# Level weights of a gated slot attention: six levels in 64-column tiles placed by ScalarE, three of eight products on VectorE

## The chip, the cores and the metric

The kernel is one program on the 8 cores of one Trainium2 chip. Each core has a matrix engine (TensorE, PE in the profile; its weight loads are PEld), VectorE (DVE), ScalarE (ACT), GpSimd (POOL) and SyncE (SP), which only issues DMAs here. A core computes one of four batch elements; two cores share each element and differ only in which half of the tokens they store. Nothing is passed between cores. The metric is the device time of the slowest core in microseconds (us).

## The reference

The input `x` is 4 batches of 256 tokens with 256 features. Three blocks follow each other, each with a residual and a layer norm: a gated slot attention, four experts picked by token id, and a top-2 mixture of six experts of width 176. The attention, with 16 heads of width 128 and 128 slots, is where the change lies:

```python
q = short_conv(h @ Wq, cq); k = short_conv(h @ Wk, ck)       # 4 taps over time, then silu
v = short_conv(h @ Wv, cv); w = l2norm(short_conv(h @ Ww, cv))
g = log_sigmoid(h @ Wf1 @ Wf2); beta = sigmoid(h @ Wb)
def step(carry, xs):                                          # over the 256 tokens
    gt = exp(g_t); bw = b_t[:, :, None] * w_t
    Sk = Sk * gt[:, :, None, :] + k_t[..., :, None] * bw[:, :, None, :]
    Sv = Sv * gt[..., None] + bw[..., None] * v_t[:, :, None, :]
    a = softmax(einsum('bhd,bhdm->bhm', q_t, Sk) * SCALE)
    o_t = einsum('bhm,bhmd->bhd', a, Sv)
o = o * rsqrt(mean(o * o) + EPS) * norm_w * sigmoid(h @ Wg1 @ Wg2 + bg2); return o @ Wo
```

The scan is computed without a loop over tokens. The output is `o_t = sum_s W[s,t] v_s`, with the weight `W[s,t] = sum_m bw[s,m] * decay_m(s..t) * a[t,m]` for s <= t. The diagonal s = t needs no decay (level 0). All other pairs are split into levels 1 to 8: level l pairs a token s in the left half with a token t in the right half of the same block of 2^l tokens. There the decay is a suffix product of s times a prefix product of t, so one matmul of decayed `bw` (stationary) with decayed probabilities (moving) gives all weights of the level. Pairs of levels 1 to 6 lie inside diagonal squares of 64 by 64 tokens, those of level 7 between the two halves of 128 tokens, those of level 8 between two blocks of 128.

## The kernel before

Four passes over head groups (`body(h, ...)`, h = 0 to 3) handle 4 heads each; a tile of one group is 128 partitions by `N` = 1024 columns (4 heads x 256 tokens), or `HALF` = 512 for the right halves of a level. The order on every engine is the order in which the code is written, and counted semaphores tie the engines together. Each group goes through these stages:

- the logits, level by level, into which the projections of the next group are woven: 12 "pieces" (`pe_piece`, L522 and L526). Pieces 0 to 7 are the four convolved projections, each of which ACT scales by a first tap (L885) and DVE by three more (`dve_taps`, L1129); pieces 8 to 11 are the two low-rank gates, of which ACT takes a sigmoid (L899, L903). The pieces share the two PSUM banks `j0` and `j1`. Piece 8 waits until DVE has finished the taps of piece 6, piece 9 until those of piece 7 are done, pieces 10 and 11 for the sigmoids of 8 and 9;
- the softmax: ACT takes exponentials (L1064) of transposed logits; PE transposes the probabilities back (L715) into the banks `m0` and `m1`, from where DVE (L1246) and ACT (L1067) copy one half each to `a_t`;
- the weights: PE makes level 0 from `bw_t` and `a_t` (L724, banks `s0` and `s1`) and then the eight levels in the order `W_ORDER`, k = 1 to 8, alternating between the banks `t0` and `t1`. The moving operand of each level, the decayed probabilities `ap_t`, is a product that POOL makes (L1505), into a ring of `APS` = 3 buffers. DVE puts each result into its places of the square `wd_t` with a predicated copy under a byte mask (L1268, L1280). ACT copies level 8 to `wx_t` (L1073);
- `w_norms` (L562, banks `m0`, `m1`) and `diagonal` (L562, banks `s0`, `s1`) of the next group, sums over the slots with a stationary matrix of ones; ACT takes logarithms and exponentials of the former (L927, L932);
- the outputs (L776, L779) from `wd_t`, `wx_t` and the values, then their norm, a transpose (L795), the gate, and the product with Wo (L611).

After the fourth group come the two expert blocks. Before the first group starts, a table of masks is loaded as f32 (`og_t`) and POOL spreads it to bytes (`spread_mask`, L1425). SP loads the weights of the mixture (`w_mix`, 2259 KB) into `wts` once the projections of the last group are through.

Of the kernel before, what the change touches and what calls it, by code (L numbers as in the profile page):

```python
# [92 lines left out]
M_RIGHT = HALF // NBLK  # L93
M_DIAG = (LEVELS - 1) * HALF
M_BLOCK = (LEVELS - 1) * M_RIGHT + P
M_COLS = M_DIAG + N

# [23 lines left out]
def build(nc, a):  # L121
# [409 lines left out]
    def _(pe):  # L531
# [93 lines left out]
        def body(h, par, n, last, ahead):  # L625
# [100 lines left out]
            mm.then_inc(w_d, 1)
            piece(2 * T_G)

            for k, l in enumerate(W_ORDER, 1):
# [8 lines left out]
                if l == 1:  # L738
                    mm = sum_slots(out[:, :], ap)
                    mm.then_inc(w_d, 1)  # L740
                    continue

                if l in (LEVELS - 2, LEVELS - 1):
                    u = 1 << (l - 1)
# [857 lines left out]
```

## Time and profile before

| | |
|---|---|
| median of 3 runs | 318.68 us (318.65 to 318.87) |
| the profiled execution | 319.08 us |
| its span on core 0, the slowest | 317.0 us (other cores 313.0 to 315.9) |
| PE busy | 292.3 us, 92% |
| DVE, ACT, POOL busy | 221.8, 190.9, 159.9 us |
| head groups 0 to 3: first output matmul at | 94.98, 155.18, 217.23, 265.12 us |

The span is the time from the first to the last instruction on a core; 2.08 us of the profiled execution lie around it. In rows of a timeline "x16" counts matmul records: an f32 matmul leaves two of them, a transpose one. In square brackets stands how long the engine had been idle before, and for whom it waited. A duration includes the flow of the last result out of the array, so the next row can begin before a row ends, and the pace is read from the starts. A line number is one of the kernel before; the kernel after has other numbers.

### The profile page before, as it was taken

The numbers are of one execution on the slowest core, as the hardware profiler recorded it, in microseconds if no ns is written. First come the engines' busy times: TensorE is split into PE (matmuls) and PEld (weight loads), VectorE is DVE, ScalarE is ACT, GpSimd is POOL, SyncE is SP. The second block draws the span as 40 slices with busy tenths as digits, with TensorE's granted clock in tenths as the row PEclk, the third lists the DMA queues.
The fourth block names the chain that finished last, engine by engine and source line by source line (L and its number), as shares of the span: only waits on it lengthen the run. The fifth ranks groups of instructions, "written<-read, shape, count | busy, mean of one in ns | idle before, by whom it ended". The sixth has DMA issues, their size and how long they took to land. (4 is left out here: it accounts for less than half of the span.)

```text
span 317.0 us, 5456 instructions; the slowest of 8 cores (313.0 to 317.0 us)
## 1 busy us (share of the span) xinstructions
PE 292.3 (92%) x1984; PEld 255.5 (81%) x1984; DVE 221.8 (70%) x440; ACT 190.9 (60%) x340; POOL 159.9 (50%) x140
## 2 busy tenths in 40 slices
PE   6999899999988999999899999989988898999694
PEld 5786688988957899897789998968978787878593
DVE  1486798989838898895669989956745654644462
ACT  1388989859667884596487837955964302223150
POOL 0024299555557983184778741657997470000000
PEclk9999999999999999999999999999999799999769
DMA  6949851201013211021041000037410000000000
GB/s 160 319 101 276 238 126 47 64 32 67 35 33 69 66 69 66 15 86 33 2 105 30 0 3 0 2 93 217 128 72 2 0 2 2 0 0 0 2 1 17
DMA packets 6250, 20.46 MB, mean 65 GB/s; under 512 B 832, under 2 KB 1232, under 8 KB 5968
## 3 DMA queue, kind: packets, MB, share of 16 engines
q1 hardware_dynamic: 6224, 20.12, 22.2%
q8 instruction: 16, 0.26, 0.3%
q14 instruction: 10, 0.08, 0.1%
HBM read 19.97 MB, written 0.15 MB: 63 GB/s over the span
## 5 line engine op out<-in xcount | busy, mean ns | idle before, releaser
L1129 DVE SCALAR_TENSOR_TENSOR pre<-j,taps_t,pre 128x255 f32<-128x255 f32 (+2 forms) x192 | 78.0, 474 | 14.7 <-ACT pre L885 14.7
L522 PE MATMUL j<-x_t,wts 128*128 128x256 f32 x256 | 62.6, 389 | 4.3 <-DVE pre L1129 2.4
L522 PEld LDWEIGHTS j<-x_t,wts 128*128 128x128 f32 x256 | 47.6, 194 | 14.1 <-issue 8.6
L1505 POOL TENSOR_TENSOR ap_t<-a_t,lev 128x512 f32<-128x512 f32 x28 | 36.2, 1312 | 40.6 <-ACT a_t L1067 24.9
L1485 POOL TENSOR_TENSOR s_t<-s_t,tm_t 128x512 f32<-128x512 f32 x28 | 36.0, 1284 | 21.3 <-DVE tm_t L1213 21.2
L885 ACT ACTIVATE pre<-j,taps_t 128x256 f32<-128x256 f32 x64 | 26.7, 470 | 23.3 <-PE j L522 23.3
L1280 DVE COPY_PREDICATED wd_t<-msk,t 128x512 f32<-128x512 uint8 (+1 forms) x28 | 25.0, 892 | 16.8 <-PE t L562 7.9
L752 PEld LDWEIGHTS t<-ap_t,lev 128*128 128x128 f32 x256 | 29.9, 192 | 1.9 <-issue 1.5
L752 PE MATMUL t<-ap_t,lev 128*128 128x64 f32 x256 | 29.9, 274 | 1.2 <-DVE wd_t L1280 1.2
L681 PE MATMUL s<-am_t,rt_t 128*128 128x128 f32 x224 | 29.9, 278 | 1.2 <-DVE am_t L1200 0.5
L681 PEld LDWEIGHTS s<-am_t,rt_t 128*128 128x128 f32 x224 | 27.2, 192 | 2.2 <-DVE am_t L1196 1.1
L1213 DVE TENSOR_TENSOR tm_t<-s,lev 128x512 f32<-128x512 f32 x28 | 19.4, 692 | 12.9 <-PE s L681 12.9
L1518 POOL TENSOR_TENSOR sm<-sm 128x2 f32<-128x2 f32 (+1 forms) x3 | 2.0, 656 | 50.2 <-DVE sm L1331 50.2
L645 PEld LDWEIGHTS m<-pre,ap_t 128*128 128x128 f32 x192 | 24.6, 191 | 1.2 <-ACT ap_t L948 0.2
L645 PE MATMUL m<-pre,ap_t 128*128 128x128 f32 x192 | 25.4, 275 | 0.0
L1462 POOL TENSOR_TENSOR lev<-lev 128x512 f32<-128x512 f32 x20 | 24.6, 1232 | 0.0
L1454 POOL TENSOR_TENSOR lev<-lev 128x512 f32<-128x512 f32 x20 | 22.7, 1135 | 0.8 <-ACT lev L997 0.8
L1025 ACT ACTIVATE rt_t<-t 128x512 f32<-128x512 f32 x28 | 16.4, 585 | 10.0 <-PE t L661 10.0
L997 ACT ACTIVATE lev<-lev 128x1024 f32<-128x1024 f32 x20 | 21.6, 1079 | 0.0
L1033 ACT ACTIVATE a_t<-lev 128x512 f32<-128x512 f32 x24 | 15.3, 638 | 5.1 <-POOL lev L1462 3.9
L948 ACT ACTIVATE ap_t<-pre 128x512 f32<-128x512 f32 x24 | 15.1, 631 | 4.8 <-PE m L645 4.8
L1196 DVE TENSOR_TENSOR am_t<-m,cst 128x512 f32<-128x512 f32 x24 | 16.4, 685 | 1.0 <-PE m L645 1.0
(187 smaller groups left out, 552.4 us busy)
## 6 DMA issues: line engine op xcount, KB each, us to landing
wts<-in_w_proj SPq DMA_DIRECT2D x16, 512.0 KB, 4.3
wts<-in_w_mix SPq DMA_DIRECT2D x1, 2259.0 KB, 10.3
wts<-in_w_low SPq DMA_DIRECT2D x8, 256.0 KB, 4.0
beta_b<-beta_scratch SPq DMA_DIRECT2D x4, 512.0 KB, 6.1
wo_t<-in_w_o SPq DMA_DIRECT2D x4, 512.0 KB, 5.3
pre<-in_w_ctx SPq DMA_DIRECT2D x1, 1024.0 KB, 7.0
cst<-in_consts SPq DMA_DIRECT2D x1, 576.0 KB, 10.7
og_t<-in_masks SPq DMA_DIRECT2D x1, 288.0 KB, 10.9
```

Source lines behind the costliest of these rows:

```text
L522: mm = nc.tensor.matmul(out, wts[:, o:o + P], x_t[:, c * T:(c + 1) * T], start=(c == 0), stop=(c == DC - 1))
L645: mm = nc.tensor.matmul(out[:, b * P:(b + 1) * P], left_stationary(keys, kl_t, b, l), right_of_batch(queries, b, l), start=True, stop=True)
L681: mm = nc.tensor.matmul(out[:, b * P:(b + 1) * P], buf(rt_t, l)[:, b * P:(b + 1) * P], buf(am_t, l)[:, b * P:(b + 1) * P], start=True, sto ...
L752: mm = nc.tensor.matmul(out[:, i * w2:(i + 1) * w2], q_of(par, l)[:, i * P:(i + 1) * P], ap[:, i * w2:(i + 1) * w2], start=True, stop=True)
L885: nc.scalar.activation(pt(par, which)[:, s * T:(s + 1) * T], J[i % 2][:, j * T:(j + 1) * T], ACT.Copy, scale=tap_col(h, s, which, TAPS - 1 ...
L997: nc.scalar.activation(kept_pair(l, u), kept_pair(l - 1, u), ACT.Copy).then_inc(kpt, 1)
L1129: nc.vector.scalar_tensor_tensor(y[:, n:T], J[i % 2][:, j * T:(j + 1) * T - n], tap_col(h, s, which, TAPS - 1 - n), y[:, n:T], ALU.mult, A ...
L1280: nc.vector.copy_predicated(right(wd_t[rows, :], l), compact(msk[rows, (l - 1) * HALF:l * HALF], l), compact(TP[k % 2][rows, :], l)).then_ ...
L1454: nc.gpsimd.tensor_tensor(halves(p_of(par, l), u)[:, :, 1, :], hp[:, :, 1, :], hp[:, :, 0, u - 1:u].to_broadcast([P, N // (2 * u), u]), AL ...
L1462: nc.gpsimd.tensor_tensor(halves(q_of(par, l), u)[:, :, 0, :], halves(qv, u)[:, :, 0, :], hp[:, :, 1, u - 1:u].to_broadcast([P, N // (2 * ...
L1485: nc.gpsimd.tensor_tensor(dst, dst, src, ALU.add).then_inc(sas, 1)
L1505: nc.gpsimd.tensor_tensor(compact(ap_t[:, k % APS * HALF:(k % APS + 1) * HALF], l), right(a_t[:, :], l), factor, ALU.mult).then_inc(aps, 1)
```

## The change

- Level 0 and levels 1 to 6 are computed in squares of 64 by 64: `near_tiles` issues for each of the 8 blocks of 128 tokens two matmuls, one with output partitions 0 to 63 and one with 64 to 127. Level 0 has 64 stationary and 64 moving columns per matmul, a level 64 and 32. Level 1 no longer goes through a stationary of ones but through `bw_t`, and its moving factor is the gate itself instead of `bwg_t`. Level 7 takes its 64 stationary columns as before; level 8 is unchanged. The banks are now those in `WB`.
- DVE writes levels 0 to 6 to a compact `ws_t` of 512 columns: level 0 by a multiplication with a 64 by 64 identity, the others by predicated copies of 256 elements per partition instead of 512. ACT copies the two rows of squares from `ws_t` to `wd_t`, and level 7 from its bank to `wd_t`, ahead of its copy to `wx_t`.
- The order of levels is 3, 2, 5, 4, 6, 1, 7, 8. The products of the 1st, 3rd and 5th of them (levels 3, 5, 6) are made by DVE, each as two instructions of 256 elements per partition that read `m0` and `m1`; POOL makes the other five. The ring of `ap_t` has 6 buffers.
- PE gets two small matmuls (`keep_warm(2)`) ahead of level 0 and waits there for both halves of `a_t` at once; `w_norms` waits for DVE's products, as they read its banks; the second half of `diagonal` waits for the copy to `wx_t`.
- ACT waits for `w_norms` before it loads the table for logarithms, not after.
- The masks come from DRAM as bytes, ready to use; POOL spreads none.
- SP loads `w_mix` after the outputs of group 2 instead of before.

```diff
-W_ORDER = (2, 3, 4, 5, 1, 6, 7, 8)
+W_ORDER = (3, 2, 5, 4, 6, 1, 7, 8)
+W_SMALL = 6
+TS = 64
-APS = 3
+APS = 6
+AP_VECTOR = (1, 3, 5)
+    WB = [SP_[0], SP_[1], TP[0], TP[1], SP_[0], SP_[1], TP[0], TP[1], SP_[1]]
@@ SP
-        sp.dma_start(og_t[:, 0:M_BLOCK], a["masks"]).then_inc(d_msk, 16)
+        sp.dma_start(msk[:, :], a["masks"]).then_inc(d_msk, 16)
             if h == G - 2:
                 sp.wait_ge(proj, PIECES * G)
                 sp.wait_ge(sgd, 4 * G)
+                sp.wait_ge(o_d, 2 * (G - 1))
                 sp.dma_start(wts[:, 0:X_COLS], a["w_mix"]).then_inc(d_tail[2], 16)
@@ PE, diagonal
             for half in range(2):
+                if half and h > 0:
+                    pe.wait_ge(wxs, h)
@@ PE, the weights
-            for half in range(2):
-                pe.wait_ge(ats[half], h + 1)
-                for i in range(4 * half, 4 * half + 4):
-                    mm = nc.tensor.matmul(SP_[half][:, i % 4 * P:(i % 4 + 1) * P], bw_t[:, i * P:(i + 1) * P],
-                                          a_t[:, i * P:(i + 1) * P], start=True, stop=True)
-            mm.then_inc(w_d, 1)
+            def near_tiles(bank, stationary, moving, width):
+                for i in range(NBLK):
+                    for q in range(P // TS):
+                        n = i * (P // TS) + q
+                        mm = nc.tensor.matmul(bank[q * TS:(q + 1) * TS, i * width:(i + 1) * width],
+                                              stationary[:, n * TS:(n + 1) * TS], moving[:, n * width:(n + 1) * width],
+                                              start=True, stop=True)
+                return mm
+
+            keep_warm(2, out=WB[0])
+            pe.wait_ge(ats[0], h + 1)
+            pe.wait_ge(ats[1], h + 1)
+            near_tiles(WB[0], bw_t, a_t, TS).then_inc(w_d, 1)
             piece(2 * T_G)
 
             for k, l in enumerate(W_ORDER, 1):
-                pe.wait_ge(aps, 8 * h + k)
-                if k <= 2:
+                if k in AP_VECTOR:
+                    pe.wait_ge(apv, vector_products(h, k))
+                else:
+                    pe.wait_ge(aps, pool_products(h, k))
+                if k in (2, 3):
                     pe.wait_ge(mxs, 2 * h + 2)
-                else:
-                    pe.wait_ge(wps, 8 * h + k - 1)
-                out = TP[k % 2]
+                elif 4 <= k <= 7:
+                    pe.wait_ge(wsl, 7 * h + k - 3)
+                elif k == 8:
+                    pe.wait_ge(wsl, 7 * h + 6)
+                out = WB[k]
+                if l <= W_SMALL:
+                    mm = near_tiles(out, q_of(par, l), ap, TS // 2)
...
                     piece(2 * T_S + 1)
                     if not last:
+                        pe.wait_ge(apv, vector_products(h, 8))
                         w_norms(h + 1)
-            pe.wait_ge(wps, 8 * h + 8)
+            pe.wait_ge(wps, 2 * (h + 1))
+            pe.wait_ge(w7s, h + 1)
             pe.wait_ge(wxs, h + 1)
@@ ACT
+            act.wait_ge(wsl, 7 * h + 7)
+            for q in range(P // TS):
+                rows = slice(q * TS, (q + 1) * TS)
+                nc.scalar.activation(tiles(wd_t[rows, :], P)[:, :, q * TS:(q + 1) * TS],
+                                     tiles(ws_t[rows, :], TS), ACT.Copy).then_inc(wps, 1)
+            act.wait_ge(w_d, 9 * h + 8)
+            nc.scalar.activation(wd_t[0:P // 2, :].rearrange("p (i t) -> p i t", t=P)[:, :, P // 2:P],
+                                 WB[7][0:P // 2, :].rearrange("p (i t) -> p i t", t=P // 2), ACT.Copy).then_inc(w7s, 1)
             act.wait_ge(w_d, 9 * h + 9)
-            nc.scalar.activation(wx_t[:, :], TP[LEVELS % 2][:, :], ACT.Copy).then_inc(wxs, 1)
+            nc.scalar.activation(wx_t[:, :], WB[8][:, :], ACT.Copy).then_inc(wxs, 1)
@@ DVE
+            def scaled_probs(k, half):
+                l = W_ORDER[k - 1]
...
+                ap = nc.vector.tensor_tensor(compact(ap_t[:, o:o + HALF // 2], l), right(MP[half][:, :], l),
+                                             p_right(par, l)[:, half * n:(half + 1) * n, :], ALU.mult)
+                if half:
+                    ap.then_inc(apv, 1)
             nc.vector.tensor_copy(a_t[:, 0:HC], MP[0][:, :]).then_inc(ats[0], 1)
+            scaled_probs(AP_VECTOR[0], 0)
+            dve.wait_ge(ats[1], h + 1)
+            scaled_probs(AP_VECTOR[0], 1)
             if not last:
                 dve_taps(dve, h + 1, nxt, CONV_PIECES - 2, range(2, TAPS))
+            for k in AP_VECTOR[1:]:
+                scaled_probs(k, 0)
+                scaled_probs(k, 1)
+            if not last:
                 dve_taps(dve, h + 1, nxt, CONV_PIECES - 1)
+            nc.vector.tensor_tensor(tiles(ws_t[:, :], TS), tiles(WB[0][:, 0:NBLK * TS], TS),
+                                    diag_mask.unsqueeze(1).to_broadcast([P, NBLK, TS]), ALU.mult).then_inc(wsl, 1)
-                nc.vector.copy_predicated(right(wd_t[rows, :], l), compact(msk[rows, (l - 1) * HALF:l * HALF], l),
-                                          compact(TP[k % 2][rows, :], l)).then_inc(wps, 1)
+                nc.vector.copy_predicated(right(ws_t[:, :], l), compact(msk[:, (l - 1) * TR:l * TR], l),
+                                          compact(WB[k][:, 0:TR], l)).then_inc(wsl, 1)
@@ POOL
             for k, l in enumerate(W_ORDER, 1):
+                if k in AP_VECTOR:
+                    continue
```

On PE, in the weight stage of groups 0 to 2, this stood before (t is a bank of the levels, s one of level 0, j one of the pieces):

```order
L715 MATMUL m1<-cst,am_t 128x128 x4
L724 MATMUL s0<-a_t,bw_t 128x128 x4
L724 MATMUL s1<-a_t,bw_t 128x128 x4
L526 MATMUL j0<-f1_t,wts 128x256 x2
L752 MATMUL t1<-ap_t,lev 128x64 x8
L526 MATMUL j1<-f1_t,wts 128x256 x2
L752 MATMUL t0<-ap_t,lev 128x64 x8
L752 MATMUL t1<-ap_t,lev 128x64 x8
L752 MATMUL t0<-ap_t,lev 128x64 x8
```

and this stands at the same place now:

```order
L735 MATMUL m1<-cst,am_t 128x128 x4
L553 MATMUL s0<-cst 128x128 x2
L745 MATMUL s0<-a_t,bw_t 64x64 x16
L544 MATMUL j0<-f1_t,wts 128x256 x2
L745 MATMUL s1<-ap_t,lev 64x32 x16
L544 MATMUL j1<-f1_t,wts 128x256 x2
L745 MATMUL t0<-ap_t,lev 64x32 x16
L745 MATMUL t1<-ap_t,lev 64x32 x16
L745 MATMUL s0<-ap_t,lev 64x32 x16
```

The pieces stand where they stood; two matmuls are new ahead of level 0, and each of the others has become twice as many with half the columns.

On DVE, the stretch from its copy of the probabilities (to `a_t`) to the sum over the exponentials, before:

```order
L1246 COPY a_t<-m0 128x512
L1129 SCALAR_TENSOR_TENSOR pre<-j0,taps_t,pre 128x254 x2
L1129 SCALAR_TENSOR_TENSOR pre<-j0,taps_t,pre 128x253 x2
L1129 SCALAR_TENSOR_TENSOR pre<-j1,taps_t,pre 128x255 x2
L1129 SCALAR_TENSOR_TENSOR pre<-j1,taps_t,pre 128x254 x2
L1129 SCALAR_TENSOR_TENSOR pre<-j1,taps_t,pre 128x253 x2
L1260 TENSOR_REDUCE sm<-am_t 128x8
```

and now:

```order
L1289 COPY a_t<-m0 128x512
L1254 TENSOR_TENSOR ap_t<-m0,lev 128x256
L1254 TENSOR_TENSOR ap_t<-m1,lev 128x256
L1162 SCALAR_TENSOR_TENSOR pre<-j0,taps_t,pre 128x254 x2
L1162 SCALAR_TENSOR_TENSOR pre<-j0,taps_t,pre 128x253 x2
L1254 TENSOR_TENSOR ap_t<-m0,lev 128x256
L1254 TENSOR_TENSOR ap_t<-m1,lev 128x256
L1254 TENSOR_TENSOR ap_t<-m0,lev 128x256
L1254 TENSOR_TENSOR ap_t<-m1,lev 128x256
L1162 SCALAR_TENSOR_TENSOR pre<-j1,taps_t,pre 128x255 x2
L1162 SCALAR_TENSOR_TENSOR pre<-j1,taps_t,pre 128x254 x2
```

Two products stand ahead of the last taps of piece 6 (from `j0`) and four more ahead of the taps of piece 7 (from `j1`).

On ACT, from the sigmoids of the last piece on, now (the kernel before has neither of the rows that write `wd_t`):

```order
L927 ACTIVATE pre<-j1,taps_t 128x256 x2
L949 ACT_TABLE_LOAD
L951 ACTIVATE rt_t<-m0,sm 128x512
L951 ACTIVATE rt_t<-m1,sm 128x512
L1100 ACTIVATE wd_t<-ws_t 64x8x64 x2
L1103 ACTIVATE wd_t<-t1 64x8x64
L1106 ACTIVATE wx_t<-s1 128x512
```

Three copies now stand ahead of the copy to `wx_t`.

## Rows read from the trace of the kernel before

**Rows 1.** The page: span, and busy time by engine.

```profile
span 317.0 us, 5456 instructions; the slowest of 8 cores (313.0 to 317.0 us)
PE 292.3 (92%) x1984; PEld 255.5 (81%) x1984; DVE 221.8 (70%) x440; ACT 190.9 (60%) x340; POOL 159.9 (50%) x140
```

**Rows 2.** Timeline of PE, group 1: start, duration, engine, line, operands, records, [idle before].

```profile
134.07 2.02 PE L724 MATMUL s<-a_t,bw_t 128*128 128x128 f32 x16
135.93 1.03 PE L526 MATMUL j<-f_t,wts 128*128 128x256 f32 x4
136.79 1.89 PE L752 MATMUL t<-ap_t,lev 128*128 128x64 f32 x16
138.52 1.08 PE L526 MATMUL j<-f_t,wts 128*128 128x256 f32 x4
...
141.74 3.76 PE L752 MATMUL t<-ap_t,lev 128*128 128x64 f32 x32 [0.41 <-DVE wd_t L1280]
...
149.79 0.70 PE L747 MATMUL t<-ap_t,lev 128*32 128x32 f32 x32
151.41 1.12 PE L747 MATMUL t<-ap_t,lev 128*64 128x64 f32 x16 [0.93 <-DVE wd_t L1280]
152.46 1.16 PE L756 MATMUL t<-ap_t,lev 128*128 128x128 f32 x8
153.46 1.88 PE L562 MATMUL s<-tm_t,ones_f 128*128 128x512 f32 x4
155.18 0.61 PE L776 MATMUL m<-vc_t,wd_t 128*128 128x128 f32 x4
```

**Rows 3.** Timeline of DVE in group 1.

```profile
133.23 0.69 DVE L1246 COPY a_t<-m 128x512 f32<-128x512 f32 x1 [0.21 <-PE m L715]
133.84 4.03 DVE L1129 SCALAR_TENSOR_TENSOR pre<-j,taps_t,pre 128x254 f32<-128x254 f32 x10
137.79 1.21 DVE L1260 TENSOR_REDUCE sm<-am_t 128x8 f32<-128x1024 f32 x1
138.91 1.34 DVE L1268 COPY_PREDICATED wd_t<-msk,s 128x512 f32<-128x512 uint8 x2
```

**Rows 4.** Timeline of ACT in group 1.

```profile
134.08 0.60 ACT L1067 ACTIVATE a_t<-m 128x512 f32<-128x512 f32 x1 [0.42 <-PE m L715]
...
149.47 1.27 ACT L927 ACTIVATE rt_t<-m,sm 128x512 f32<-128x512 f32 x2
153.66 0.60 ACT L1073 ACTIVATE wx_t<-t 128x512 f32<-128x512 f32 x1 [2.92 <-PE t L756]
```

**Rows 5.** Timeline of POOL in group 1: its first four products.

```profile
134.82 5.24 POOL L1505 TENSOR_TENSOR ap_t<-a_t,lev 128x512 f32<-128x512 f32 x4 [6.53 <-ACT a_t L1067]
```

**Rows 6.** Groups by line and form, ACT and DVE: count | busy us, mean ns.

```profile
L1014 ACT ACTIVATE lev<-bw_t 128x512 f32<-128x512 f32 x4 | 2.7, 678 | 0.0
...
L1340 DVE TENSOR_TENSOR tm_t<-m,pre 128x256 f32<-128x256 f32 x2 | 0.9, 426 | 2.3 <-PE m L828 2.3
```

**Rows 7.** Timeline of DVE, group 3: a predicated copy to every second pair of elements.

```profile
254.40 1.31 DVE L1280 COPY_PREDICATED wd_t<-msk,t 128x512 f32<-128x512 uint8 x1 [0.41 <-PE t L752]
```

**Rows 8.** Timeline of PE in group 3.

```profile
247.02 2.04 PE L715 MATMUL m<-cst,am_t 128*128 128x128 f32 x8 [1.04 <-ACT am_t L1064]
248.91 3.65 PE L724 MATMUL s<-a_t,bw_t 128*128 128x128 f32 x16
...
265.12 0.68 PE L776 MATMUL m<-vc_t,wd_t 128*128 128x128 f32 x4 [0.78 <-ACT wx_t L1073]
```

**Rows 9.** Windows: stretch, length, busy us of PE, PEld, DVE, ACT, POOL, granted clock.

```profile
244.90:249.00 4.10, 3.04 (x17) 2.07 (x17) 2.72 (x8) 2.47 (x9) 0.00 (x0) 1.00 0.00 0
249.00:252.40 3.40, 3.40 (x17) 3.40 (x17) 1.98 (x3) 0.60 (x1) 2.56 (x2) 0.50 0.00 0
```

**Rows 10.** Timeline of SP: the load of the mixture's weights.

```profile
210.29 0.33 SPq L487 DMA_DIRECT2D wts<-in_w_mix  x1
```

**Rows 11.** DMA issues: queue, count, KB each, us from issue to landing.

```profile
wts<-in_w_mix SPq DMA_DIRECT2D x1, 2259.0 KB, 10.3
```

More of the change, by code:

```diff
@@ L61, with pool_products, vector_products @@
 L2_EPS = 1e-6
-APS = 3
+APS = 6
+AP_VECTOR = (1, 3, 5)
+def pool_products(h, k):
+    return (8 - len(AP_VECTOR)) * h + sum(j not in AP_VECTOR for j in range(1, k + 1))
+def vector_products(h, k):
+    return len(AP_VECTOR) * h + sum(j in AP_VECTOR for j in range(1, k + 1))
 HALF_ORDER = (1, 0)
@@ L83 @@
 C_CM = C_ONE + P
-C_COLS = C_CM + (LEVELS - 1) * P
+C_DG = C_CM + (LEVELS - 1) * P
+C_COLS = C_DG + TS
 S_F1 = 0
@@ L90 @@
 S_COLS = S_B + DC * H
[L93 to L96, printed above, removed]
+TR = NBLK * TS // 2
+M_COLS = W_SMALL * TR
 X_W1 = 0
@@ L736, in body @@
                 ap = ap_t[:, k % APS * HALF:(k % APS + 1) * HALF]
                 w2 = HALF // NBLK
[L738 to L744, printed above, removed]
-                    for i in range(NBLK):
-                        for o in range(0, w2, u):
-                            mm = nc.tensor.matmul(out[2 * o:2 * o + u, i * w2 + o:i * w2 + o + u],
-                                                  q_of(par, l)[:, i * P + 2 * o:i * P + 2 * o + u],
-                                                  ap[:, i * w2 + o:i * w2 + o + u], start=True, stop=True)
-                elif l < LEVELS:
-                    for i in range(NBLK):
-                        mm = nc.tensor.matmul(out[:, i * w2:(i + 1) * w2], q_of(par, l)[:, i * P:(i + 1) * P],
+                if l <= W_SMALL:
+                    mm = near_tiles(out, q_of(par, l), ap, TS // 2)
+                elif l == 7:
+                    for i in range(NBLK):
+                        mm = nc.tensor.matmul(out[0:w2, i * w2:(i + 1) * w2], q_of(par, l)[:, i * P:i * P + w2],
@@ L1260, in body @@
             nc.vector.tensor_reduce(zs, a_n[:, :].rearrange("p (i m) -> p i m", m=P), AX.X, ALU.add).then_inc(zrs, 1)
[L1262 to L1263 removed]
             next_weights(h, 1)
[L1265 to L1271 removed]
+            if h > 0:
+                dve.wait_ge(wps, 2 * h)
+            tiles = lambda x, w: x.rearrange("p (i t) -> p i t", t=w)
+            nc.vector.tensor_tensor(tiles(ws_t[:, :], TS), tiles(WB[0][:, 0:NBLK * TS], TS),
+                                    diag_mask.unsqueeze(1).to_broadcast([P, NBLK, TS]), ALU.mult).then_inc(wsl, 1)
             dve.wait_ge(zrs, h + 1)
             nc.vector.scalar_tensor_tensor(zz, zs, NORM_EPS, zs, ALU.mult, ALU.mult).then_inc(zzs, 1)
[L1276 to L1277 removed]
+            if is_first(h):
+                dve.wait_ge(d_msk, 16)
+            for k, l in enumerate(W_ORDER[:W_SMALL], 1):
+                dve.wait_ge(wsl, 7 * h + k)
                 next_weights(h, k + 1)
[L1279 to L1281 removed]
+                nc.vector.copy_predicated(right(ws_t[:, :], l), compact(msk[:, (l - 1) * TR:l * TR], l),
+                                          compact(WB[k][:, 0:TR], l)).then_inc(wsl, 1)
                 if k == 2 and not last:
@@ L1570 @@
                             axis=1).astype(np.float32)
+    diag = (t[:, None] % TS == np.arange(TS)[None]).astype(np.float32)
+    consts = np.concatenate([consts, diag], axis=1)
     masks = []
-    for l in range(1, LEVELS):
+    for l in range(1, W_SMALL + 1):
         h = 1 << l - 1
-        r = t[(t // h) % 2 == 1]
-        m = (t[:, None] // (2 * h) == r[None] // (2 * h)) & ((t[:, None] // h) % 2 == 0)
-        masks.append(m)
-    masks = np.concatenate(masks + [np.eye(P)], axis=1).astype(np.float32)
+        r = t[(t // h) % 2 == 1][:TS // 2]
+        j = t % TS
+        m = (j[:, None] // (2 * h) == r[None] // (2 * h)) & ((j[:, None] // h) % 2 == 0)
+        masks.append(np.tile(m, (1, NBLK)))
+    masks = np.concatenate(masks, axis=1).astype(np.uint8)
     same = {
```

39 lines of the change are left out of this document (12 added, 27 removed).

## Prediction

> **What bounds the kernel now.** The page comes first: PE is busy 292.3 of 317.0 us, far above the others [rows 1]. So in the first three head groups a change is worth what it takes from PE's own sequence, plus PE's waits there. The timeline of PE shows both in the weight stage of group 1: from level 0 at 134.07 to the first output matmul at 155.18 it waits twice, 0.41 and 0.93 us, each time for a predicated copy by DVE [rows 2]. Groups 0 and 2 stand 60.2 us earlier and 62.05 us later with the same steps. Then the timelines of DVE, ACT and POOL in the same stretch, as each of them frees a bank or delivers an operand [rows 3 to 5]. Group 3 has no pieces: there a chain of waits decides, and PE is also slower. Its level 0 takes 3.65 us against 2.02 in group 1, since from 249.0 to 252.4 the granted clock was 0.50, that is 1.2 and not 2.4 GHz; PE had been idle in part and on transposes before [rows 2, 8, 9].
>
> **PE's cost of the new tiles.** With 128 stationary columns levels 4 and 5 (32 records) last 3.76 us less some 0.17 of flow, so 1.8 us a level; 136.79 to 138.52 gives 1.73 for level 2 [rows 2]. Level 7, with 64 columns always at the same output partitions, needs 1.05 us for 16 records (151.41 to 152.46), 66 ns a record. Level 6, with 32 columns, alternating between partitions from 0 and from 64, puts 32 records into 0.70 us, of which some 0.2 is the flow out of the last one: 16 ns a record, half of the 33 that half of 66 would be [rows 2]. I read this as two squares at work at once. The new tiles alternate in the same way between partitions 0 to 63 and 64 to 127, but the trace has no such form with 64 columns. The ends are the 0.70 us of level 6 from below, and 32 x 66 ns = 2.1 us with no overlap from above. I take half of the latter, 1.05 us a level, since alternation is what both have in common. Level 0 has the same loads and I give it the same.
>
> The sum of PE's work alone: before, level 0 with 1.86, four levels of 1.76 on average, level 1 with 0.9 (two records of 512 columns; four last 1.72, from 153.46 to 155.18), level 6 with 0.70: 10.5 us. Now 7 x 1.05 + 0.44 for two more small matmuls (4 records of 0.11) = 7.8 us. So 2.7 us a group would go, and the two waits with them. But what is late next eats most of it.
>
> **What DVE's products delay.** In group 1 DVE ends the copy of half 0 at about 133.92 and could begin taps at 133.84; ten taps last until 137.87, 0.39 us each [rows 3]. Now: a half product (PSUM in, 256 elements; 426 ns alone, so about 0.37 of pace [rows 6]) until 134.2; wait for ACT's half, 134.08 + 0.60 = 134.68 [rows 4]; second half until 135.12; four taps until 136.76, against 135.4 before. Piece 8 waits for these and starts at 136.8 instead of 135.93. Then four half products (1.5 us) and six taps end at 140.57; piece 9 starts at 140.6, not at 138.52 [rows 2, 3]. PE meanwhile: two small matmuls, level 0 from 134.75 (it waits for both halves) to 135.8, idle 1.0; piece 8 to 137.66; the first level (3) to 138.7; idle 1.9. Piece 9 to 141.45, levels 2, 5, 4 to 144.6, pieces 10 and 11 (0.86 each, as 135.93 to 136.79) to 146.3, `w_norms` 1.72 to 148.05, levels 6 and 1 to 150.15, level 7 to 151.2, level 8 (1.00) to 152.2, first half of `diagonal` (0.86) to 153.05.
>
> POOL's products are no limit: 1.31 us each [rows 5], the first four from 134.82 done by 140.1. DVE's later work is none either: the sum, level 0 by one multiplication of 0.69, as the copy [rows 3], at 142.3 before level 4 asks for the bank at 143.6. Queued behind DVE's waits are only its own next copies.
>
> **What ACT's copies delay.** Level 1 is the last to be placed: its predicated copy goes to every second element. Such a copy of 512 to pairs took 1.31, of 512 elements in long runs 0.73 [rows 3, 7]; for 256 I take 0.77, and the bounds are 0.46 and 1.31. From 150.15 + 0.2 it ends at 151.15. ACT, which is free from about 150.9 (`w_norms` ready at 148.3, table load 1.28, logarithms 1.27 [rows 4]), makes four copies: two from SBUF (678 ns, pace 0.57 [rows 6]), two from PSUM (0.60 [rows 4]), together 2.25 us, to 153.4. Before, one of them was enough and it hid behind `diagonal`, which now waits for it in its second half: 153.45 to 154.3. Outputs start at 154.3 instead of 155.18: **0.9 us a group, 2.6 for groups 0 to 2**. After that each step hangs on the same ones as before.
>
> **Group 3.** No taps: Level 0 starts 0.68 us later than the 248.91 of before, as in group 1 (134.75 for 134.07), at 249.6. DVE's products follow within 2 us and hold nothing up. Seven levels are 7.35 us, plus half of the 2.8 us that lie in the slow stretch, so level 1 is through at 258.4. Then 0.2 + 0.77 + 2.25 us as above: outputs at 261.6 against 265.12 [rows 8], **3.5 us**. POOL's five products end at 249.7 + 5 x 1.31 = 256.3, in time.
>
> **Edits at no cost.** The masks: POOL's spreading lay in its idle time, and the table becomes smaller. If a mask came late, DVE would wait once, in group 0. `w_mix` lands 10.3 us after issue; at 210.29 now, at some 220 after [rows 10, 11], and used only in the closing stage behind 265.12, so over 30 us of cover; SP's next loads are moved behind it by nothing that is waited for. The later table load on ACT costs up to 1.28 us after `w_norms`, hidden while DVE places level 1 with 0.2 us to spare.
>
> **The sum.** 319.08 - 2.6 - 3.5 = 313.0 us against the profiled execution's own time (317.0 of span and 2.08 around it). The median of the runs is 0.4 lower, 318.68, so I forecast **312.6 us**.
>
> **The rivals.**
>
> - *Slower: squares of 64 columns do not overlap.* Then a level costs 2.1 us, and level 7 with its 66 ns a record is the model, not level 6. In groups 0 to 2 level 0 and the first level hide in the idle times, and five levels lose 1.05 each: 5.25 - 0.9 = 4.35 us a group; group 3 loses 7 x 1.05 - 3.5 = 3.85. Together +16.9, 335.6 us. For it speaks that no such form is in the trace; against it the 16 ns of level 6. It decides from where 22 levels (3 x 5 + 7) eat 6.1 us: 0.28 each, a level of 1.33 us, or 42 ns a record.
> - *The clock falls in groups 0 to 2.* PE's new idle times of 1.0 and 1.9 us lie within 5 us, and ahead of the slow stretch of group 3 PE was busy 3.04 of 4.10 us, with 1.04 us of idle time and transposes behind it [rows 8, 9]. A stretch like that, 3.4 us at half the pace, costs 1.7; in three groups 5.1 us: 317.7 us. Against it: full work stands between the idle times here, and transposes stood there.
> - *The squares are faster, or the taps less late.* At 0.70 us a level, five levels a group and seven in the last give 22 x 0.35 = 7.7 us more: 305 us. If the half products cost half of what I count, piece 9 comes 1.1 us earlier: 309.3 us.
>
> The Trainium skill ("TensorE: Matmul & The Clock Gate", section "Back-to-back issue gap") says that a matmul with 1 to 64 moving columns costs an issue floor of about 25 ns, or 62 ns where the sequencer decodes it. By 62 ns a level of 32 records could not go below 1.98 us, and the time would be near 333 us, as with the first rival. The trace speaks against that: 32 records in 0.70 us [rows 2]. By 25 ns it would be 0.8 us, and nothing would change.
>
> **How the numbers follow.** The forecast gets 0.57, the fallen clock 0.15 (in all three groups or in some), the squares without overlap 0.11, the faster case 0.10, and 0.07 is for small losses that add up to the gain (DVE's products slower beside POOL, more waits on PE). The range reaches to the clock's case above and most of the way to the faster ones: 308.0 to 318.0; the low end of the bounds, 305, and the case without overlap stay outside. About 0.2% is what a measurement here can tell from no change. Faster: 0.57 + 0.10 + 0.12 of the clock's case = 0.79; same 0.06; slower 0.11 and half of the small losses = 0.15.
>
> **What would show it.** In the profile after: squares of 64 by 32 at about 33 ns a record (wrong above 42); pieces 8 and 9 preceded by idle times of 1.0 and 1.9 us that end with a tap; the second half of `diagonal` waiting 0.4 us for ACT's copy to `wx_t`; outputs of groups 0 to 3 at 94.1, 153.4, 214.6 and 259.0 (with the earlier groups' gains in it); granted clock 1.00 in groups 0 to 2. The forecast is wrong if a level takes over 1.33 us, if the clock is 0.50 in the weight stages of groups 0 to 2, or if DVE's products take much more than 0.43 us each.

## The result: slower by 1.6%, and the profile after

| | before | after |
|---|---|---|
| median | 318.77 us (318.65 to 337.83, 4 runs) | 323.58 us (323.46 to 361.13, 4 runs) |
| profiled execution | 319.08 us | 323.61 us |
| slowest core, its span | core 0, 317.0 us | core 3, 321.8 us |

The ratio is 1.0156 (95% interval 1.013 to 1.0182). The forecast was 312.6 us, with 308.0 to 318.0 as its range. In some executions of any of these kernels the cores of one die run slower than the others (337.83 and 361.13 us above); every ratio here, and every time given behind this section, leaves such executions out.

The page of after, core 3 (span; busy time by engine; TensorE's granted clock in 40 slices):

```profile
span 321.8 us, 6376 instructions; the slowest of 8 cores (313.3 to 321.8 us)
...
PE 289.3 (90%) x2440; PEld 251.3 (78%) x2440; DVE 219.3 (68%) x456; ACT 198.2 (62%) x352; POOL 143.8 (45%) x120
...
PEclk9999999999699999975999999999999768999769
```

PE is busy 3.0 us less than on core 0 of before [rows 1], although part of it ran at a lower clock, yet the core takes longer. A slice of the clock row is 8 us: the clock falls in the slices of 80 to 88, 137 to 153 and 249 to 273 us, which hold the weight stages of groups 0, 1 and 3, and again from 298 in the closing stage. From here on a stage is the time from the probabilities' transposes to the first output matmul (L715 to L776 before, L735 to L800 after). Core 3 against itself:

| core 3, us | before | after | difference |
|---|---|---|---|
| first stage begins | 71.76 | 70.13 | -1.63 |
| stage of group 0 | 22.60 | 25.00 | +2.40 |
| stage of group 1 | 22.60 | 26.58 | +3.98 |
| stage of group 2 | 22.60 | 21.82 | -0.78 |
| stage of group 3 | 18.09 | 19.50 | +1.41 |
| between the stages | 106.87 | 106.90 | +0.03 |
| behind the last stage | 50.40 | 51.90 | +1.50 |
| span | 314.9 | 321.8 | +6.9 |

The first row is no effect of the change: over the eight cores that moment lies between 69.8 and 72.8 us before and between 69.5 and 72.3 after. The last stretch holds 10.2 us of slow clock in after, and in before 6.8 us and 1.4 more at its very end; on core 0 of before it had 10.2 us too, and was 51.88 long.

Group 1 of after on core 5, the one core whose clock stayed up there (timeline of PE: start, duration, engine, line, operands, records, [idle before]); it answers to [rows 2]:

```profile
133.82 1.15 PE L745 MATMUL s<-a_t,bw_t 128*64 128x64 f32 x32 [0.33 <-ACT a_t L1091]
135.83 1.10 PE L544 MATMUL j<-f_t,wts 128*128 128x256 f32 x4 [0.86 <-DVE pre L1162]
136.87 1.13 PE L745 MATMUL s<-ap_t,lev 128*64 128x32 f32 x32
139.50 1.10 PE L544 MATMUL j<-f_t,wts 128*128 128x256 f32 x4 [1.50 <-DVE pre L1162]
140.53 2.06 PE L745 MATMUL t<-ap_t,lev 128*64 128x32 f32 x64
...
147.09 1.12 PE L745 MATMUL s<-ap_t,lev 128*64 128x32 f32 x32
148.04 1.10 PE L745 MATMUL t<-ap_t,bw_t 128*64 128x32 f32 x32
148.98 1.12 PE L774 MATMUL t<-ap_t,lev 128*64 128x64 f32 x16
...
152.46 1.13 PE L580 MATMUL s<-tm_t,ones_f 128*128 128x512 f32 x2 [0.41 <-ACT wx_t L1106]
153.42 0.61 PE L800 MATMUL m<-vc_t,wd_t 128*128 128x128 f32 x4
```

A level of squares takes 0.95 us from start to start (147.09, 148.04, 148.98), 30 ns a record. The waits stand where the prediction put them, and from the first transpose (131.60) to the first output it takes 21.82 us. Now the same steps on core 3:

```profile
140.67 1.60 PE L544 MATMUL j<-f_t,wts 128*128 128x256 f32 x4 [1.50 <-DVE pre L1162]
142.20 3.63 PE L745 MATMUL t<-ap_t,lev 128*64 128x32 f32 x64
145.64 1.90 PE L745 MATMUL s<-ap_t,lev 128*64 128x32 f32 x32
147.47 3.78 PE L544 MATMUL j<-g_t,wts 128*128 128x256 f32 x8
...
159.35 0.61 PE L800 MATMUL m<-vc_t,wd_t 128*128 128x128 f32 x4
```

Everything behind the idle 1.50 us is about twice as long. The windows of core 3 (stretch, length, busy us of PE, PEld, DVE, ACT, POOL, granted clock, DMA share, GB/s) say why: 0.50 of the clock from 141.1 for 10.2 us. The last line is the stage of group 2 at full clock, 21.8 us long where the same stage took 22.6 before.

```profile
137.70:141.10 3.40, 1.90 (x36) 1.46 (x36) 3.40 (x9) 3.37 (x5) 2.80 (x3) 1.00 0.00 0
141.10:151.30 10.20, 10.20 (x109) 8.71 (x108) 5.98 (x9) 4.01 (x7) 4.57 (x2) 0.50 0.12 27
198.80:220.60 21.80, 18.70 (x285) 14.38 (x284) 15.53 (x30) 18.53 (x30) 11.10 (x7) 1.00 0.01 2
```

Seven of eight cores have such a stretch in group 1 (6.8 or 10.2 us long, stage 24.97 to 26.59), core 3 alone in group 0 and core 2 alone in group 2.

Group 3 on core 3, PE:

```profile
253.40 1.30 PE L745 MATMUL s<-a_t,bw_t 128*64 128x64 f32 x32
254.54 1.07 PE L745 MATMUL s<-ap_t,lev 128*64 128x32 f32 x32
255.44 2.03 PE L745 MATMUL t<-ap_t,lev 128*64 128x32 f32 x64
261.20 3.63 PE L745 MATMUL s<-ap_t,lev 128*64 128x32 f32 x64 [3.73 <-DVE ws_t L1316]
264.61 1.93 PE L745 MATMUL t<-ap_t,bw_t 128*64 128x32 f32 x32
...
269.93 0.68 PE L800 MATMUL m<-vc_t,wd_t 128*128 128x128 f32 x4 [0.91 <-ACT wx_t L1106]
```

and DVE, whose selection of level 0 (L1316) PE waits for:

```profile
253.28 1.75 DVE L1254 TENSOR_TENSOR ap_t<-m,lev 128x256 f32<-128x256 f32 x5 [0.64 <-ACT a_t L1091]
254.95 1.33 DVE L1302 TENSOR_SCALAR f_t<-g_t 128x256 f32<-128x256 int32 x1
256.31 3.02 DVE L1305 SCALAR_TENSOR_TENSOR f_t<-g_t,f_t 128x256 f32<-128x256 int32 x2
259.25 1.21 DVE L1310 TENSOR_REDUCE sm<-am_t 128x8 f32<-128x1024 f32 x1
260.38 0.67 DVE L1316 TENSOR_TENSOR ws_t<-s,cst 128x512 f32<-128x512 f32 x1
```

The token comparisons (L1302, L1305) take 4.3 us, from 254.95 to 259.25. Before they took 283 and 2 x 425 ns (groups of DVE by line and form, before):

```profile
L1255 DVE SCALAR_TENSOR_TENSOR f_t<-g_t,f_t 128x256 f32<-128x256 int32 x2 | 0.8, 425 | 0.1
...
L1252 DVE TENSOR_SCALAR f_t<-g_t 128x256 f32<-128x256 int32 x1 | 0.3, 283 | 0.0
```

What is new beside them is POOL, which scales its probabilities at that time. Before, the comparisons ended at 249.89, just when POOL began (249.84, core 0); now DVE's own products stand ahead of them and push them behind POOL's start:

```profile
253.39 2.74 POOL L1538 TENSOR_TENSOR ap_t<-a_t,lev 128x512 f32<-128x512 f32 x2 [5.67 <-ACT a_t L1091]
256.10 1.55 POOL L1538 TENSOR_TENSOR ap_t<-a_t,pre 128x512 f32<-128x512 f32 x1
257.61 2.85 POOL L1538 TENSOR_TENSOR ap_t<-a_t,lev 128x512 f32<-128x512 f32 x2
```

Two causes are thus supposed. **A**: PE's idle times ahead of pieces 8 and 9 bring the clock down in groups 0 to 2. **C**: in group 3 DVE's comparisons are slowed by POOL beside them. The rivals are **B**, that the small form of the new tiles and not the idle time costs the clock, and **D**, that the comparisons are slow for their new place on DVE, whoever runs beside them.

### The profile page after: what moved, and what is told of

Read it like the earlier page. It is cut to its first block and busy times, and to the rows that moved or that the text cites. A ratio compares the mean times of both kernels' runs of the same rounds, so it can differ in the third digit from the quotient of the medians.

```text
span 321.8 us, 6376 instructions; the slowest of 8 cores (313.3 to 321.8 us)
## 1 busy us (share of the span) xinstructions
PE 289.3 (90%) x2440; PEld 251.3 (78%) x2440; DVE 219.3 (68%) x456; ACT 198.2 (62%) x352; POOL 143.8 (45%) x120
## 5 line engine op out<-in xcount | busy, mean ns | idle before, releaser
L1162 DVE SCALAR_TENSOR_TENSOR pre<-j,taps_t,pre 128x255 f32<-128x255 f32 (+2 forms) x192 | 78.0, 472 | 13.0 <-ACT pre L909 12.9
L540 PE MATMUL j<-x_t,wts 128*128 128x256 f32 x256 | 61.2, 382 | 3.9 <-DVE pre L1162 2.1
L540 PEld LDWEIGHTS j<-x_t,wts 128*128 128x128 f32 x256 | 46.6, 190 | 13.0 <-issue 7.9
L1519 POOL TENSOR_TENSOR s_t<-s_t,tm_t 128x512 f32<-128x512 f32 x28 | 35.9, 1282 | 21.8 <-DVE tm_t L1246 21.7
L1538 POOL TENSOR_TENSOR ap_t<-a_t,lev 128x512 f32<-128x512 f32 x16 | 21.4, 1352 | 34.5 <-ACT a_t L1091 25.6
L1246 DVE TENSOR_TENSOR tm_t<-s,lev 128x512 f32<-128x512 f32 x28 | 19.4, 691 | 12.9 <-PE s L701 12.9
L1488 POOL TENSOR_TENSOR lev<-lev 128x512 f32<-128x512 f32 x20 | 22.6, 1131 | 0.8 <-ACT lev L1021 0.8
L1471 POOL TENSOR_TENSOR pre<-pre,beta_b 128x1024 f32<-128x1024 f32 x4 | 12.4, 3094 | 22.4 <-DMA beta_b<-beta_scratch 22.4
L745 PEld LDWEIGHTS s<-ap_t,lev 128*64 128x64 f32 x384 | 15.3, 167 | 7.1 <-POOL ap_t L1538 3.8
L745 PE MATMUL s<-ap_t,lev 128*64 128x32 f32 x384 | 16.4, 247 | 3.7 <-DVE ws_t L1316 3.7
L1057 ACT ACTIVATE a_t<-lev 128x512 f32<-128x512 f32 x24 | 15.3, 638 | 5.4 <-POOL lev L1496 3.9
## 6 DMA issues: line engine op xcount, KB each, us to landing
cst<-in_consts SPq DMA_DIRECT2D x1, 608.0 KB, 10.2
```

The costliest lines, as they stand in the source:

```text
L540: mm = nc.tensor.matmul(out, wts[:, o:o + P], x_t[:, c * T:(c + 1) * T], start=(c == 0), stop=(c == DC - 1))
L745: mm = nc.tensor.matmul(bank[q * TS:(q + 1) * TS, i * width:(i + 1) * width], stationary[:, n * TS:(n + 1) * TS], moving[:, n * width:(n + ...
L1162: nc.vector.scalar_tensor_tensor(y[:, n:T], J[i % 2][:, j * T:(j + 1) * T - n], tap_col(h, s, which, TAPS - 1 - n), y[:, n:T], ALU.mult, A ...
L1246: nc.vector.tensor_tensor(compact(buf(tm_t, l), l), compact(SP_[l % 2][:, :], l), decay, ALU.mult).then_inc(sms, 1)
L1488: nc.gpsimd.tensor_tensor(halves(p_of(par, l), u)[:, :, 1, :], hp[:, :, 1, :], hp[:, :, 0, u - 1:u].to_broadcast([P, N // (2 * u), u]), AL ...
L1519: nc.gpsimd.tensor_tensor(dst, dst, src, ALU.add).then_inc(sas, 1)
```

## The experiments

All start from the kernel after. Fills are matmuls of constants whose results nobody uses.

### A against B: the idle times filled

`e1_warm` puts 128 x 128 fills into both idle times, `e1b_warm_tiles` squares of 64 stationary by 32 moving columns, 14 and 24 of them; `e8_gap9` fills the second alone.

```diff
             near_tiles(WB[0], bw_t, a_t, TS).then_inc(w_d, 1)
+            if not last:
+                fill(4, WB[1])                   # not in e8_gap9
             piece(2 * T_G)
...
                 if k == 1:
+                    if not last:
+                        pe.wait_ge(mxs, 2 * h + 2)
+                        fill(7, WB[2])
                     piece(2 * T_G + 1)
```

> The kernel after, with the idle time of PE in groups 0 to 2 filled: 4 small matmuls of 128 by 128 (0.22 us each) ahead of piece 8 and 7 ahead of piece 9, into banks that are free there. Theory A, the idle times of 0.86 and 1.50 us ahead of pieces 8 and 9 are what lets the clock fall: no stretch at 0.50 in the weight stages of groups 0 to 2 on any core, each stage (transposes of the probabilities to first output) 21.8 to 22.0 us on all cores, where the kernel after shows 25.0 or 26.6 us with a slow stretch; the time falls by about 4.5 us to some 319. Rival B, the clock falls because the squares of 64 columns count for little: slow stretches remain in group 1 on most cores and the time stays above 322.

> As e1_warm, but the gaps are filled with squares of 64 stationary and 32 moving columns at alternating output partitions, 14 ahead of piece 8 and 24 ahead of piece 9 (0.065 us each, the same 0.9 and 1.5 us). Theory A (any work keeps the clock up) expects what e1_warm shows, about 319 us and no slow stretch. If squares keep the clock up less well than full tiles (B in part), slow stretches remain on some cores in group 1 and the time lies between e1_warm and the kernel after, 320 to 323.5 us.

> As e1_warm, but only the gap ahead of piece 9 (1.50 us) is filled; the one ahead of piece 8 (0.86 us) stays. If the longer gap alone lets the clock fall: no slow stretch in groups 0 to 2, 316 us as e1_warm. If both gaps together are needed for the fall, the same. If the gap ahead of piece 8 with ACT's wait of 0.33 us before it were enough by itself, slow stretches stay in group 1 and the time is above 320.

Measured: 316.16 us (ratio to before 0.9915, 0.9886 to 0.9944), 316.24 us (0.9916, 0.9886 to 0.9947) and 316.5 us (0.9948, 0.9927 to 0.997). For the first two about 319 us were expected: the gain is 7.4 us and not 4.5, as the slowest core of after was hit in two groups, by 3.2 and 4.7 us. PE of e1_warm in group 1, core 4:

```profile
136.17 1.16 PE L553 MATMUL s<-cst 128*128 128x128 f32 x8
137.16 1.04 PE L544 MATMUL j<-f_t,wts 128*128 128x256 f32 x4
138.13 1.12 PE L748 MATMUL s<-ap_t,lev 128*64 128x32 f32 x32
139.19 1.83 PE L553 MATMUL t<-cst 128*128 128x128 f32 x14
140.85 1.03 PE L544 MATMUL j<-f_t,wts 128*128 128x256 f32 x4
```

No wait stands ahead of the pieces, and the window over this stage has full clock:

```profile
132.90:154.70 21.80, 21.05 (x307) 16.82 (x306) 15.51 (x29) 18.49 (x29) 11.13 (x7) 1.00 0.17 50
```

In all three kernels the 24 stages of groups 0 to 2 (three on each of eight cores) last 21.82 to 21.87 us, with no slow stretch. A stands; B falls, since the squares themselves serve as fills. Counted over the profiled executions of this document, the clock fell in 28 of the 72 stages of groups 0 to 2 where both idle times were left (after, e2_tokens, e5_poolwait; on 7, 8 and 7 of the eight cores), and in none of 120 where the one ahead of piece 9 was filled (these three kernels, e3_both, e12_mix_early). Filling that one is enough: e8_gap9 leaves 0.86 us ahead of piece 8, and the clock stays up. Whether 1.50 us would bring it down without the 0.86 us ahead of it was not tried. Pieces 8 and 9 start no earlier with the fills: DVE decides that. Group 3, which was left alone, still takes 17.0 to 19.5 us.

### C: the comparisons ahead of POOL's products

`e2_tokens`, in DVE's program of group 3:

```diff
+            if last:
+                dve.wait_ge(d_tail[0], 16)
+                nc.vector.tensor_scalar(eid[:, :], tok, ...).then_inc(ge1, 1)
+                ...
             dve.wait_ge(at_d, 2 * h + 1)
...
-            if last:
-                ... (the same lines, behind the products)
```

> The kernel after, with DVE's three comparisons of the token ids (one 128x256 tensor_scalar, two scalar_tensor_tensor) moved ahead of its copy of the probabilities in group 3, where GpSimd stands idle. Theory C, they took 1.33 and 1.5 us each instead of 0.28 and 0.42 because GpSimd's products ran beside them: they take 0.28 and 0.42 again, PE's wait of 3.7 us for level 0's selection falls to about 0.5, the weight stage of group 3 from 19.4 to some 16.5 us, and the time falls by about 3 us to 320.5. Rival D, they are slow for another reason (where the ids lie, the integer type, the DMAs landed later): they stay at 1.3 and 1.5 us and the time stays at 323.

Measured: 316.8 us (0.9962, 0.9931 to 0.9993), where 320.5 was expected. DVE on core 0, comparisons, copy, products, selection:

```profile
252.47 0.29 DVE L1290 TENSOR_SCALAR f_t<-g_t 128x256 f32<-128x256 int32 x1
252.79 0.89 DVE L1293 SCALAR_TENSOR_TENSOR f_t<-g_t,f_t 128x256 f32<-128x256 int32 x2
...
255.17 1.75 DVE L1254 TENSOR_TENSOR ap_t<-m,lev 128x256 f32<-128x256 f32 x5 [0.56 <-ACT a_t L1091]
...
257.96 0.68 DVE L1316 TENSOR_TENSOR ws_t<-s,cst 128x512 f32<-128x512 f32 x1
```

The stage of group 3 is 13.0 to 13.5 us (one core 14.16), where it was 18.6 to 19.5. That is 6 us, twice what was expected, since two things go: about 4 us of waiting (on the core of e1_warm whose clock did not fall behind the wait the stage was 17.03), and the slow clock that followed the wait on the others. Groups 0 to 2 keep their slow stretches, each core in one group or two (stages of 23.42 to 26.64).

### C against D: the same late place, POOL idle

`e5_poolwait` leaves the comparisons behind DVE's products, and lets POOL's products of group 3 wait for them.

```diff
             pool.wait_ge(ats[1], h + 1)
+            if last:
+                pool.wait_ge(ge1, E_X - 1)
```

> The kernel after, with the token comparisons at their new, late place, but GpSimd's products of group 3 waiting until they are done, so that GpSimd stands idle beside them. Theory C (GpSimd's products beside them slow them): 0.28 and 0.42 us again at the same place, where the kernel after shows 1.33 and 1.5. Rival D (the place, the operand or the data): still 1.3 and 1.5 us. The products start some 3 us later, which may cost PE a wait of its own; the time is 318 to 323 by C, above 323.5 by D.

Measured: 323.64 us, from a single execution and so without an interval. DVE's groups by line and form:

```profile
L1305 DVE SCALAR_TENSOR_TENSOR f_t<-g_t,f_t 128x256 f32<-128x256 int32 x2 | 0.9, 426 | 0.1
...
L1302 DVE TENSOR_SCALAR f_t<-g_t 128x256 f32<-128x256 int32 x1 | 0.3, 280 | 0.0
```

By these durations C stands and D falls. The time itself missed the expectation: it is no shorter than after's 323.58 and lies where D was expected, for another reason. POOL is now the one that is late, PE waits 2.23 us for it, and seven cores have 6.8 to 17.1 us of slow clock at that place (stages of 18.03 to 20.73; 15.55 on the one core without). PE on core 4, with 64 records in 3.4 us instead of 1.9:

```profile
253.16 1.07 PE L745 MATMUL s<-ap_t,lev 128*64 128x32 f32 x32
256.46 3.63 PE L745 MATMUL t<-ap_t,lev 128*64 128x32 f32 x64 [2.23 <-POOL ap_t L1540]
259.89 2.33 PE L745 MATMUL s<-ap_t,lev 128*64 128x32 f32 x40
```

### Both together, and the weights' load

`e3_both` is e1_warm and e2_tokens in one kernel; `e12_mix_early` is e3_both with the load of `w_mix` at its old place.

```diff
-                sp.wait_ge(o_d, 2 * (G - 1))     # e12_mix_early, ahead of the load of w_mix
```

> The filled gaps of e1_warm and the moved token comparisons of e2_tokens together. Theory: the two losses are separate and add up. Stages of groups 0 to 2 at 21.84 us on every core without a slow stretch, group 3 at 13.3 as in e2_tokens: from 323.6 us, 7.4 less for the gaps and 6 for the comparisons, 310 to 311.5 us. If e1 and e2 had won the same time twice (a slow core merely replaced by another), it stays at 315.

> e3_both with the mixture's weights loaded at their old place, ahead of the outputs of group 2. Expected: no difference beyond the noise of the clock's phase, 310.4 to 311.7 us, since in both cases they have landed long before the closing stage reads them. A difference of over 1 us would mean that the load disturbs PE's or GpSimd's stage at either place.

Measured: 310.69 us (0.9768, 0.9713 to 0.9822) and 310.98 us (0.9776, 0.9736 to 0.9815), both as expected. The stages are 21.84 to 21.88 and 13.0 to 14.3 us, so the two repairs nearly add up: 7.4 and 6.8 us alone, 12.9 together. Issuing `w_mix` 10 us earlier makes no difference that these runs can tell. SP's timeline of e3_both:

```profile
217.60 0.33 SPq L505 DMA_DIRECT2D wts<-in_w_mix  x1
```

and of e12_mix_early:

```profile
207.48 0.33 SPq L504 DMA_DIRECT2D wts<-in_w_mix  x1
```

### Who scales the probabilities

`e4_pool` gives all eight products to POOL, so DVE's taps are as early as before; `e6_pool_warm_tokens` adds 7 fills ahead of piece 10 and the earlier comparisons.

```diff
-AP_VECTOR = (1, 3, 5)
+AP_VECTOR = ()
...
                 if k == 4:                        # e6_pool_warm_tokens
+                    if not last:
+                        fill(7, MP[0])
                     piece(2 * T_S)
```

> The kernel after with all eight products on GpSimd again and none on DVE (squares, ACT's copies, masks and loads as in the kernel after). Theory A: piece 8 then starts right after level 0 and piece 9 within 0.2 us of the first level, so the idle times ahead of them are gone; a new one of about 1.5 us comes ahead of piece 10, for ACT's sigmoid, behind three levels without a gap. If the clock holds there, stages of groups 0 to 2 last 21 to 21.8 us and the time is about 317 to 319; if the squares alone pull the clock down (B), slow stretches stay in group 1 and the time is above 321.

> A version meant to beat both: all products on GpSimd (e4_pool), the token comparisons moved (e2_tokens), and 7 small matmuls in the gap of 1.69 us that e4_pool shows ahead of piece 10. Expected: stages of groups 0 to 2 at 21.1 us on every core, none with a slow stretch (e4_pool had one of 3.4 us per group on its two slowest cores, 22.5 to 22.8 us), group 3 at 15.4 as in e4_pool or less: about 309 to 311 us. If the fall in e4_pool was not due to that gap, its two slow cores come back and the time is 314.

Measured: 314.85 us (0.988, 0.9848 to 0.9912) and 311.78 us (0.9783, 0.9727 to 0.9839). The first is below the 317 to 319 us expected, as the stage of group 3 became shorter too; the second is above its 309 to 311. Stages of 21.10 to 21.13 us where the clock stays up: DVE's products cost 0.74 us a group. The idle time moves to piece 10, and cores 2 and 5 lose 1.4 to 1.7 us in each group behind it, core 7 in group 0; PE of core 5 in e4_pool:

```profile
141.02 1.10 PE L745 MATMUL s<-ap_t,lev 128*64 128x32 f32 x32
143.81 3.05 PE L544 MATMUL j<-g_t,wts 128*128 128x256 f32 x8 [1.69 <-ACT pre L922]
```

With the fills all 24 stages are 21.10 to 21.13. Group 3 takes 15.3 to 15.5 us in both kernels: eight products of POOL are its limit, and DVE's three are worth 2 us there. The comparisons are 425 and 283 ns in e4_pool although they stand behind the copy of the probabilities: without DVE's products they end about when POOL begins.

### A kernel that beats both

`e10_hybrid` takes the better of each: in groups 0 to 2 all products on POOL and the fills ahead of piece 10, in group 3 three products on DVE, comparisons ahead. `e11_fill_all` fills four more idle times:

```diff
+                if i == 0 and last:
+                    fill(3, J[0])      # ahead of the logits' transposes; 4 ahead of the probabilities'
...
+            if last:
+                fill(5, J[0])          # ahead of the outputs of group 3
             pe.wait_ge(wps, 2 * (h + 1))
...
+        keep_warm(13, out=J[0])        # closing stage
         pe.wait_ge(ln_x, 2 * TB)
```

> A version meant to beat both: in groups 0 to 2 all products on GpSimd with the gap ahead of piece 10 filled (stages of 21.1 us in e6_pool_warm_tokens), in group 3 the three products on DVE with the moved token comparisons (13.0 to 14.1 us in e3_both, 15.3 to 15.5 with all on GpSimd). Adding the best stage of each: 310.7 less 3 x 0.73 is 308.5 us. If GpSimd is the limit at some place where the two meet, it stays at 310.5.

> e10_hybrid with small matmuls in PE's other idle times too: 3 ahead of the logits' transposes, 4 ahead of the probabilities' and 5 ahead of the outputs in group 3, 13 in the closing stage ahead of the sums over tokens, where PE idles 2.9 us and every core shows a slow stretch of 3.4 to 6.8 us behind it. If idle time is what lets the clock fall there too, the slow stretches at 240 to 250 and near 290 us go, worth up to 0.3 to 1.1 us and some 1.5 us: 306 to 307 us. If those stretches have another cause, the time is as e10_hybrid and the stretches stay.

Measured: 307.87 us (0.9699, 0.9652 to 0.9745; executions of 307.5 to 309.27) and **306.2 us (0.9616, 0.9579 to 0.9653)**, both near what was expected. e11_fill_all has stages of 21.10 to 21.16 and 13.07 to 13.43 us; behind the last one 47.9 to 48.0 us remain on six cores and 49.4 to 49.5 on the two whose clock fell for 3.4 us at 288 to 290, against 49.4 to 50.7 in e10_hybrid. The four fills were tried together only. A window over the stage of group 3 of e11_fill_all:

```profile
236.00:256.00 20.00, 19.27 (x329) 17.65 (x328) 14.06 (x29) 6.79 (x16) 9.84 (x8) 1.00 0.01 2
```

## Why the prediction was wrong

- **PE's cost of the new tiles: right.** 0.95 us a level was measured, 1.05 forecast, 0.70 and 2.1 were the bounds. The first rival, squares that do not overlap, did not come: its threshold was 42 ns a record, the trace has 30. The 62 ns a record that the prediction quotes and sets aside did not come either. The 25 ns beside it, which it lets stand, are no lower bound here: level 6 of before took 16 ns a record [rows 2].
- **What DVE's products delay: right in groups 0 to 2.** 0.41 us a half product (0.43 at most was allowed); idle times of 0.86 and 1.50 us for 1.0 and 1.9; DVE's wait for ACT's half 0.45.
- **What ACT's copies delay: right.** 0.41 us of waiting for `wx_t`, 0.4 forecast. So a group at full clock gains 0.75 us where 0.9 stood.
- **"The clock falls in groups 0 to 2": the mechanism was seen, its price and its chance were wrong.** The rival was priced at one stretch of 3.4 us, 1.7 us a group. Measured were 6.8 and 10.2 us, that is 3.1 and 4.7 us in the group that it hits (24.98 and 26.58 less 21.84); on most cores it hit group 1 alone, on cores 2 and 3 two groups. The price came from [rows 9], where one stretch of 3.4 us stands. The argument against it, that full work stands between the idle times, did not hold on seven of eight cores. The chance given, 0.15, was low, since the slowest of eight cores sets the time and it is enough that one falls. With the fills this term is worth 7.4 us (e1_warm).
- **"POOL's products are no limit" and DVE's that "hold nothing up": this step failed for group 3, and no rival had it.** The token comparisons, which stand on DVE between its products and level 0's selection, have no term in the prediction at all. Both lists were checked for who ends when, not for who runs beside whom; the 0.07 for small losses names DVE's products as slower beside POOL, but those kept their time. The comparisons went from 1.13 us (283 + 2 x 425 ns) to 4.3, level 0 was selected late, PE idled 3.73 us and its clock fell behind that. The stage was 18.6 to 19.5 us instead of 14.6 (18.1 less 3.5); moving the comparisons is worth 6.8 us (e2_tokens). With them moved the stage is 13.0 to 13.5 us on seven cores, so without this loss the group would have gained more than the 3.5 us forecast.
- **Edits at no cost: right for `w_mix`** (e12_mix_early). The masks and ACT's later table load show no wait of PE of their own in the trace; neither was tried alone.

Together: 312.6 us were forecast, and e3_both, which is the change without its two disturbances, runs at 310.69. That the two lie 2 us apart is partly luck: groups 0 to 2 gave 2.2 us for 2.6, group 3 about 5 for 3.5. The sum was sound for the order of the work and blind to the two things that the work does to its surroundings. What stays open is what decides on which core and in which group the clock falls: after had it in 1, 7 and 1 of the stages of groups 0, 1 and 2, and e2_tokens, with the same steps there, in 3, 5 and 4.

## What to carry to other kernels

When a change shortens PE's work ahead of a wait that does not move, the time turns into idle time, and idle time can cost more than it holds: price it as the chance that one of eight cores falls, times the longest slow stretch that such a place might bring, and put cheap matmuls into the gap. When an engine is given work in a new place, list what each other engine runs at that moment, what the new work pushes later, and look there for operations of DVE that read nothing but SBUF while POOL runs. A product handed to another engine may pay in one group and cost in the next: here DVE's three products cost 0.74 us where taps wait behind them, and gain 2 us in the last group.
